# A gated delta-rule attention in a two-layer decoder: the normalisation split over three engines, ScalarE's order of copies changed, and TensorE's products of zeros left out

**Trace summary.** How to read it: one execution, slowest core, us unless ns; L and a number is a source line. 1 busy time by engine, 2 the same in 40 slices (tenths; PEclk the granted TensorE clock), 3 DMA queues, 4 the chain that set the end, 5 groups by cost and what they waited for, 6 DMA issues and landing times. The chain is left out here.

```text
span 767.4 us, 11148 instructions; the slowest of 8 cores (759.0 to 767.4 us)
## 1 busy us (share of the span) xinstructions
PE 615.7 (80%) x3720; PEld 440.0 (57%) x3720; DVE 411.5 (54%) x1276; ACT 271.7 (35%) x783; POOL 204.5 (27%) x374
## 2 busy tenths in 40 slices
PE   3999997777767757867684898789789898099997
PEld 2777775446446524744473455578555555077775
DVE  3766664778695876487612565511254575232222
ACT  1666665344224313331503564511043374021110
POOL 0243337664834646172001191000100100000000
PEclk9999998686788587768885586989876899589999
DMA  4343422653211212124006920097000000000000
GB/s 114 124 145 125 144 91 76 131 117 103 77 67 55 72 56 61 51 80 140 1 0 101 170 92 2 1 305 271 1 1 1 1 1 1 25 1 0 1 1 14
DMA packets 29075, 54.08 MB, mean 70 GB/s; under 512 B 17973, under 2 KB 19895, under 8 KB 27960
## 3 DMA queue, kind: packets, MB, share of 16 engines
q1 hardware_dynamic: 29018, 53.37, 24.6%
HBM read 50.47 MB, written 1.44 MB: 68 GB/s over the span
## 5 line engine op out<-in xcount | busy, mean ns | idle before, releaser
L552 DVE SCALAR_TENSOR_TENSOR a_acc<-bank,a_scalars,a_acc 128x254 f32<-128x254 f32 (+2 forms) x144 | 59.1, 471 | 30.5 <-ACT a_acc L968 30.2
L1125 PE MATMUL bank<-a_xnT,a_wbuf 128*128 128x256 f32 x320 | 73.7, 386 | 0.0
L1125 PEld LDWEIGHTS bank<-a_xnT,a_wbuf 128*128 128x128 f32 x320 | 61.4, 194 | 9.5 <-issue 1.5
L1161 PEld LDWEIGHTS bank<-a_head,a_beta 128*128 128x128 f32 x256 | 42.9, 246 | 5.8 <-DVE a_head L730 4.2
L2129 DVE TENSOR_TENSOR e_hidden<-e_gated,bank 128x256 f32<-128x256 f32 x28 | 11.8, 421 | 62.8 <-PE bank L2190 62.7
L1161 PE MATMUL bank<-a_head,a_beta 128*128 128x128 f32 (+3 forms) x256 | 41.4, 318 | 2.3 <-DVE a_head L730 2.1
L2145 ACT ACTIVATE e_gated<-bank 128x256 f32<-128x256 f32 x28 | 10.8, 384 | 73.1 <-PE bank L2182 70.8
L1249 PE MATMUL bank<-g_ident,a_aged 128*128 128x128 f32 x28 | 10.4, 371 | 30.3 <-DVE a_aged L654 23.7
L1200 PE MATMUL bank<-a_spread_near,a_xn 64*128 64x128 f32 (+1 forms) x128 | 27.5, 517 | 7.7 <-ACT a_xn L1027 7.6
L794 POOL TENSOR_TENSOR a_head<-a_head,a_beta 128x256 f32<-128x256 f32 x16 | 12.9, 808 | 77.3 <-ACT a_head L986 77.3
L1200 PE MATMUL bank<-g_moe_down,a_xn 64*128 64x512 f32 x64 | 21.5, 781 | 13.1 <-ACT a_xn L1032 11.6
(11 more groups left out here) (317 smaller groups left out, 1513.0 us busy)
## 6 DMA issues: line engine op xcount, KB each, us to landing
a_rows<-near_groups SPq DMA_DIRECT2D x30, 512.0 KB, 4.0
a_wbuf<-in_a_w SPq DMA_DIRECT2D x16, 640.0 KB, 4.0
w_moe_gate<-in_e_wg SPq DMA_DIRECT2D x1, 3584.0 KB, 14.3
w_moe_up<-in_e_wu SPq DMA_DIRECT2D x1, 3584.0 KB, 25.1
g_moe_down<-in_e_wd SPq DMA_DIRECT2D x1, 3584.0 KB, 34.5
a_far_dots<-in_m_codes SPq DMA_DIRECT2D x8, 384.0 KB, 4.6
w_moe_gate<-in_m_scales SPq DMA_DIRECT2D x24, 128.0 KB, 9.7
a_dots<-in_a_wo SPq DMA_DIRECT2D x1, 2048.0 KB, 10.1
```

The lines of the kernel that those rows point to most:

```text
L552: conv_step.rise(dve.scalar_tensor_tensor(acc[p][:, c, :, late:], bank[:, :, 0:T - late], scalar(h, 4 * c + j), acc[p][:, c, :, late:], AL ...
L1125: ins = pe.matmul(o, w[:, c, i * P:(i + 1) * P], xnT[:, c, :], start=(c == 0), stop=(c == KT - 1))
L1161: return pe.matmul(o, centring, rhs, start=first, stop=last)
```

**Old kernel.**

| | us |
|---|---|
| median of 3 runs (slowest core) | 770.13 |
| the runs | 769.26, 770.13, 783.38 |
| profiled execution, its own time | 769.19 |
| its span on the slowest core (core 2) | 767.4 |
| spans of all cores | 759.0 to 767.4 |
| granted TensorE clock, all cores | 0.830 to 0.838 |

**Reference program.**

```python
def step(S, xs):
    q_t, k_t, v_t, a_t, b_t = xs
    Sk = jnp.einsum('bhvk,bhk->bhv', S, k_t)
    S = a_t[..., None] * S - (b_t[..., None] * (Sk - v_t))[..., None] * k_t[:, :, None, :]
    o_t = jnp.einsum('bhvk,bhk->bhv', S, q_t)
    return (S, o_t)
...
mu = o.mean(-1, keepdims=True)
var = ((o - mu) ** 2).mean(-1, keepdims=True)
o = (o - mu) * lax.rsqrt(var + 1e-05) * ln_g + ln_b
g = jax.nn.sigmoid(x @ Wg.T).reshape(B_, T_, H, DV)
o = (o * g).reshape(B_, T_, H * DV)
return o @ Wo.T
```

**Patch.**

- `inverse_root` leaves its result in its PSUM bank `p_o`, and no longer in SBUF. `normalise` falls apart: VectorE scales a whole chunk in one operation that reads PSUM (`scale_chunk`, at x = 2 and 6), ScalarE adds the bias (`shift`), GpSimd multiplies by the gate (`gate_out`). Only the last chunk's gate stays on VectorE.
- On ScalarE the copies of a group stand first; copying out, squares and inverse root follow, at other groups than before.
- `add_zeros`, a product of the identity with zeros that adds nothing to `p_o`, is left out.
- The reduction by far keys is cut into two parts (x = 3 and x = 5), and the ageing of stored blocks goes from VectorE to GpSimd. GpSimd's preparations are made in fewer operations and in another order.
- At a block's end the two halves of the packing are signalled one by one, and half of the far products start before VectorE's copy is done.

```diff
         square = dots_flat[:, 5 * 8 * P:5 * 8 * P + CH * LANES]
-        inverse = dots_flat[:, 5 * 8 * P + CH * LANES:5 * 8 * P + 2 * CH * LANES].rearrange("p (x l) -> p x l", l=LANES)
         centring = beta[0][:, 0, :]
...
         centring_made, squared, var_psum, logged, rooted = (counts(k) for k in ("centring_made", "squared", "var_psum", "logged", "rooted"))
-        scaled, gated = counts("scaled"), counts("gated")
+        scaled, shifted, gated, gated_last = (counts(k) for k in ("scaled", "shifted", "gated", "gated_last"))
+        far_added = counts("far_added")
         out_psum, added = counts("out_psum"), counts("added")
...
             done = sum(len(blocks_turned(kk, gg)) for kk in range(BLOCKS) for gg in range(PER_BLOCK) if (kk, gg) < (k, g))
-            return done + min(k, BLOCKS - 1)
+            return done + 2 * min(k, BLOCKS - 1)

         def lifts_before(n):
...

-        def added_before(n):
-
-            return lifts_before(n) + sum(len(FAR_SLICES[x]) for k in range(1, BLOCKS) for x in range(PER_BLOCK) if PER_BLOCK * k + x < n)
+        def far_added_before(n):
+
+            return sum(len(FAR_SLICES[x]) for k in range(1, BLOCKS) for x in range(PER_BLOCK) if PER_BLOCK * k + x < n)

         def reduced_before(n):
...
                 k, x = divmod(i, PER_BLOCK)
-                count += 2 * ((x % PER_CHUNK == 2) + (x == 4) + (k > 0 and x == 0) + (k > 0 and x == 3))
+                count += 2 * ((x % PER_CHUNK == 2) + (x == 4) + (k > 0 and x in (0, 3, 5)))
             return count
...
                 far_out.wait(sp, 2 * (BLOCKS - 1))
-                reduced.wait(sp, reduced_before(PER_BLOCK * (BLOCKS - 1) + 4))
+                reduced.wait(sp, reduced_before(PER_BLOCK * (BLOCKS - 1) + 6))
                 wo_loaded.rise(sp.dma_start(wo, g.dram["a0_wo"]))
...
                     if before == 1:
-                        q_added.wait(dve, added_before(n))
+                        q_added.wait(dve, lifts_before(n))
                         q_lifted.rise(dve.tensor_tensor(wide(lifted_q[0]), near_view(1, KIND_Q), wide(inclusive), ALU.mult))
                     elif before == 2:
-                        q_added.wait(dve, added_before(n))
+                        q_added.wait(dve, lifts_before(n))
                         dve.tensor_tensor(wide(lifted_q[0]), near_view(2, KIND_Q)[:, 0:N], wide(inclusive), ALU.mult)
                         q_lifted.rise(dve.tensor_tensor(wide(lifted_q[1]), near_view(2, KIND_Q)[:, N:2 * N],
                                                         wide(since_group[f][:, N, 1:N + 1]), ALU.mult))
                     elif before == 3:
-                        q_added.wait(dve, added_before(n))
+                        q_added.wait(dve, lifts_before(n))
                         chunk_step.wait(dve, 4 * (m + 1))
...
                         reduce_by(far_keys(N, CH), since_chunk[0][:, N:CH], t0 + N, t0 + CH)
-                    if k and x == 3:
+                    if k and x in (3, 5):
+                        first, last = (CH, CH + 2 * N) if x == 3 else (CH + 2 * N, ROWS)
                         block_step.wait(dve, k)
                         reduced.wait(dve, marks[0])
-                        reduce_by(far_keys(CH, ROWS), since_block[:, 0:CH], t0 + N, t0 + N + CH)
-                        if k < BLOCKS - 1:
-                            block_done.wait(dve, k)
-                            packed_psum.wait(dve, packs_before(k - 1, PER_BLOCK) + 1)
-                            for src in range(k):
-                                if src < k - 1:
-                                    block_aged.wait(dve, 1)
-                                block_aged.rise(dve.tensor_tensor(block_u[:, src], block_u[:, src], bcast(since_block[:, CH], 2, ROWS), ALU.mult))
+                        reduce_by(far_keys(first, last), since_block[:, first - CH:last - CH], k * ROWS + first, k * ROWS + last)

...

-                def normalise(m, l0, l1):
+                def scale_chunk(m, l0=0, l1=LANES):

                     rooted.wait(dve, m + 1)
-                    part = slice(l0, l1)
-                    o = residual(m * CH, (m + 1) * CH)[:, :, part]
-                    z = lanes_g[:, part, m * CH:(m + 1) * CH].rearrange("p l x -> p x l")
-                    scaled.rise(dve.scalar_tensor_tensor(o, o, ln[:, 0:1], inverse[:, :, part], ALU.mult, ALU.mult))
-                    normals[0] += 1
-                    scaled.wait(dve, normals[0])
-                    gated.rise(dve.scalar_tensor_tensor(o, o, ln[:, 1:2], z, ALU.add, ALU.mult))
-
-                normals = [0]
+                    o = residual(m * CH, (m + 1) * CH)[:, :, l0:l1]
+                    inverse = p_o[m % 2][:, :].rearrange("p (x l) -> p x l", l=LANES)[:, :, l0:l1]
+                    scaled.rise(dve.scalar_tensor_tensor(o, o, ln[:, 0:1], inverse, ALU.mult, ALU.mult))
+
+                def gate_last(l0, l1, done):
+
+                    scaled.wait(dve, done)
+                    o = residual(T - CH, T)[:, :, l0:l1]
+                    z = lanes_g[:, l0:l1, T - CH:T].rearrange("p l x -> p x l")
+                    gated_last.rise(dve.scalar_tensor_tensor(o, o, ln[:, 1:2], z, ALU.add, ALU.mult))

...
                         wait_far_laid(dve)
-                        packed_psum.wait(dve, packs_before(k, PER_BLOCK) + 1)
+                        packed_psum.wait(dve, packs_before(k, PER_BLOCK) + 2)
                         packed_by_dve.rise(dve.tensor_copy(packed_u[0][:, 4:8], p_o[0][:, :].rearrange("p (w v) -> p w v", v=P)))
                     reduce_later(n)
...
                         weigh_rows(n + 1)
-                    if x == PER_BLOCK - 1:
-                        normalise(2 * k, 0, LANES)
-                    if k and x == PER_CHUNK - 1:
-                        normalise(2 * k - 1, 0, LANES)
+                    if x % PER_CHUNK == 2 and n > PER_CHUNK:
+                        scale_chunk(n // PER_CHUNK - 1)
                 for b in range(B):
-                    normalise(CHUNKS - 1, b * H, (b + 1) * H)
-
+                    scale_chunk(CHUNKS - 1, b * H, (b + 1) * H)
+                    gate_last(b * H, (b + 1) * H, CHUNKS + b)
                 for b in range(2):
...
                         between_step.wait(pool, 3 * m + r - 1)
-                        for g0 in range(0, PER_CHUNK, 4 // r):
-                            gs = slice(g0, g0 + 4 // r)
-                            ins = pool.tensor_tensor(
-                                between[f][:, gs, r, 0:r * LANES].rearrange("p g (i l) -> p g i l", l=LANES),
-                                between[f][:, gs, r - 1, 0:r * LANES].rearrange("p g (i l) -> p g i l", l=LANES),
-                                bcast(d[:, gs, r], 2, r), ALU.mult)
-                        between_step.rise(ins)
+                        between_step.rise(pool.tensor_tensor(
+                            between[f][:, :, r, 0:r * LANES].rearrange("p g (i l) -> p g i l", l=LANES),
+                            between[f][:, :, r - 1, 0:r * LANES].rearrange("p g (i l) -> p g i l", l=LANES),
+                            bcast(d[:, :, r], 2, r), ALU.mult))

...
                     chunk_step.wait(pool, 4 * (2 * k + 2))
-                    for t0, t1 in ((0, 4), (4, 8), (8, 12), (12, CH + 1)):
-                        ins = pool.tensor_tensor(since_block[:, t0:t1], since_chunk[1][:, t0:t1], bcast(since_chunk[0][:, CH], 1, t1 - t0), ALU.mult)
-                    block_step.rise(ins)
+                    block_step.rise(pool.tensor_tensor(since_block[:, :, :], since_chunk[1][:, :, :], bcast(since_chunk[0][:, CH], 1, CH + 1), ALU.mult))

...
                             block_done.rise(into_block(6, for_half(after[1], 2, 3)))
+
+                def age_block(k, src):
+
+                    if src == 0:
+                        packed_psum.wait(pool, packs_before(k - 1, PER_BLOCK) + 2)
+                    block_aged.rise(pool.tensor_tensor(block_u[:, src], block_u[:, src], bcast(since_block[:, CH], 2, ROWS), ALU.mult))
+
+                def gate_out(m):
+
+                    shifted.wait(pool, m + 1)
+                    o, z = (lanes[:, :, m * CH:(m + 1) * CH] for lanes in (lanes_v, lanes_g))
+                    gated.rise(pool.tensor_tensor(o, o, z, ALU.mult))

...
                         if x % PER_CHUNK == 0:
+                            prepare_group(m + 1)
+                        elif x % PER_CHUNK == 1:
+                            prepare_chunk(m + 1)
+                            if k and x == 1:
+                                prepare_block(k)
                             prepare_between(m + 1, (1, 2))
-                        elif x % PER_CHUNK == 1:
+                        elif x % PER_CHUNK == 2:
                             prepare_between(m + 1, (3,))
-                            prepare_group(m + 1)
-                        elif x % PER_CHUNK == 2:
-                            prepare_chunk(m + 1)
-                            if k and x == 2:
```

(86 more changed lines are left out.)

**Estimate beforehand.** VectorE and TensorE taking turns in the first attention's recurrence set the path. Savings of 9.7 us for each of blocks 1 and 2, 5 for block 3, 3 for block 0 (27), less two charges of 5, net 17: 753 us, range 742 to 767.

**After the run.** The kernel now needs 1.1% less time.

| | before | after |
|---|---|---|
| median us | 770.77 | 761.65 |
| ratio to before, 95% interval | | 0.9892 [0.9866, 0.9919] |
| profiled execution: span of the slowest core | 767.4 | 759.7 |
| granted clock by core | 0.830 to 0.838 | 0.803 to 0.813 |
| busy us TensorE / VectorE / ScalarE / GpSimd | 615.7 / 411.5 / 271.7 / 204.5 | 618.7 / 403.9 / 275.6 / 213.4 |

The kernel is 9.1 us faster by these medians (770.77 - 761.65), and 8.3 by the ratio; 17 us were forecast.

The account below looks back on a forecast made before the run.

Parts of the forecast that it names:

- a gain of 3 us for block 0: First attention's recurrence, block 0: its share of the 27 us saving was put at 3 us.
- the gain forecast for the block ends: Block's end: normalising partly hidden by TensorE, but packing signalled in two halves; 3 us saved.
- the 5 us charged for the clock: Cost: with the zeros gone TensorE may be granted a little less clock; 5 us charged.
- the copy's order: Block 1: ScalarE's older copy stands behind an inverse root, VectorE idles 4.36 us; copy first saves 2.7 us.
- work moved: Block 1, after the third group: half the reduction, ageing and normalising leave VectorE; 3.5 us, 1 returning at the fifth group.
- The products of zeros: They take 17.5 us in all, some ahead of a product VectorE waits for; removal saves 1.5 us a block.
- the strongest way to the other side: Without zeros the clock falls to about 0.6, TensorE's 180 us grow by 45, half on the path: about 776 us.
- The charge for GpSimd: Ageing 1,024 columns may take 3.5 us on GpSimd, a gate 2: some 24 us more there.
- The 5 us charged for VectorE's operations beside a busy GpSimd: Cost: VectorE's 288-column product took 0.77 us beside a busy GpSimd, 0.44 beside an idle one; 5 us charged.

**Why the kernel gained 9 us and not 17.**

**The main cause.** A block is eight groups of four tokens. The change shortens the fourth group of blocks 1 to 3, where 15.0, 16.2 and 13.6 us became 6.5, 6.5 and 7.7 on the slowest core: 24.2 us, of which the third groups, to which the scaling moved, took back 5.5. Two things had met there before: VectorE waited 4.36 us for a product that stood behind ScalarE's inverse root, and then did ageing, scaling and gate ahead of the next group. As means over the eight cores of one execution each, the third and fourth groups of the three blocks fell by 20.1 us, and three runs show what of it is what. With ScalarE's older copy put ahead of the inverse root, and nothing else changed in the kernel before, these groups fell by 7.9 us. With the root put back at its old group in the changed kernel they grew by 9.1, but part of that is a price the kernel before did not pay: there the scaling stood in the same group as the root and VectorE waited for it. With gate and ageing given back to VectorE in the changed kernel, they grew by 6.2. So ScalarE's order is worth about 8 us at this place and the work taken off VectorE about 6; the other 6 no run isolates. One candidate is the reduction, half of which left the fourth group: its two operations in block 1 took 1.25 and 1.39 us before and 0.74 and 0.68 after, 1.2 us less.

Less than these 20 us reached the kernel's time: block 0 alone lost 7.3, as a mean over the cores, for the reason that follows. The same holds for the parts. The order alone made the kernel before 3.5 us faster (766.6 us). The root put back made the changed kernel 13.5 (by the ratios) to 14.5 us slower, but 10.5 us of that run's growth, as a mean over the cores, stands in the seventh groups, for the same reason. Gate and ageing given back to VectorE cost only 2 us (763.7 us), within the intervals, as the block ends became 3.1 us shorter.

**The step that failed: the fifth and sixth groups of block 0.** The forecast had a gain of 3 us for block 0; it lost 6.2 (51.87 to 58.09 us), as the forecast put nothing for a wait there. The change has ScalarE square the first chunk's outputs one group earlier. The squares are written over dot products that a transfer still reads, so ScalarE waited 8.4 us for that transfer, where it had waited 2.2, and the copies of the recurrence stood behind it. With these squares in another piece of memory, and nothing else changed, the sixth group went from 11.84 to 6.34 us and the kernel from 761.7 to 755.7 us (5.9 us by the medians, 7.0 by the ratios). That is most of the 8 us between forecast and measurement, and the one part that a run isolates. It was in the code: the wait stands in `squares`, and the diff moves its call. Even without the wait block 0 took 52.7 us, 0.8 more than before, so the 3 us forecast for it were not there either. That the kernel then came within 3 us of the 753 forecast is partly luck: the gain forecast for the block ends did not come, and the 5 us charged for the clock cover only part of that.

**Copies first and work off VectorE: about right.** The forecast had, in block 1, 2.7 us for the copy's order and 3.5 us for work moved, of which 1 returned at the fifth group. Third and fourth groups together fell by 6.8 us in block 1 (8.56 less, 1.79 more), for 6.2 forecast. What returned did so at the third group, to which the scaling moved, and only 0.2 us at the fifth. The copy's order alone, in the kernel before, shortened the fourth groups of blocks 1 to 3 by 8.2 us as a mean over the cores, 2.7 a block. Of this 5.8 us were left in the mean span of a core (763.8 to 758.0 us) and 3.5 in the time of the kernel (766.6 us), which is that of its slowest core; in the profiled execution that was one on which the fourth group of block 1 shortened by only 1.0.

**The block ends: missed.** The forecast had 3 us at the ends of blocks 1 and 2; they became 0.35 and 1.9 us longer. Before, VectorE's gate and TensorE's product ended within half a microsecond of each other at the end of block 1. After, VectorE is free early and waits for the product, which TensorE makes at the low clock:

```profile
250.54 0.30 DVE L628 TENSOR_TENSOR bank<-bank,a_wbuf 128x128 f32<-128x128 f32 x1 [1.48 <-PE bank L1227]
```

The same products of block 1, on two cores of the same execution of the changed kernel, as the timelines show them:

```profile
246.78 3.69 PE L1227 MATMUL bank<-a_far_dots,a_dots 32*128 32x64 f32 x64
```

```profile
243.91 2.01 PE L1227 MATMUL bank<-a_far_dots,a_dots 32*128 32x64 f32 x64 [0.24 <-ACT a_dots L1045]
```

The windows of that block end on the first and the second of these cores, with the granted clock third from the end; the third row is the same block end in the changed kernel with the products of zeros put back, the last one in the kernel before:

```profile
236.75:250.94 14.19, 13.42 (x157) 12.48 (x156) 4.70 (x15) 1.86 (x4) 2.09 (x3) 0.50 0.14 49
```

```profile
236.91:246.39 9.48, 8.47 (x155) 7.85 (x155) 4.67 (x15) 1.86 (x4) 2.10 (x3) 0.86 0.12 41
```

```profile
237.44:246.10 8.66, 7.65 (x154) 6.98 (x153) 4.60 (x15) 1.86 (x4) 2.10 (x3) 0.94 0.11 40
```

```profile
237.02:250.86 13.84, 10.90 (x159) 9.79 (x158) 7.35 (x18) 5.07 (x7) 2.50 (x7) 0.76 0.18 58
```

At 0.86 the block end takes 9.5 us and shows the saving; at 0.50 (1.2 GHz all the time) it takes 14.2, and six of the eight cores had it so. In the kernel before it took 13.8 at 0.76. With the zeros back all eight cores took 8.6 to 9.5 us, at 0.86 to 0.97. So the new order is better here, by more than the 3 us forecast, and the low clock ate it. At the end of block 2 all eight cores of the changed kernel had 0.50, and took 19.0 to 19.4 us for 17.1 at 0.72 before (slowest core); with the zeros back, two cores had 0.91 or 0.92 there and took 13.4 and 13.5. The Trainium skill, "TensorE: Matmul & The Clock Gate", section "Part 1: The HAM clock gate", says that the gate lets all or half of the 2.4 GHz pulses through, by how busy the engine has lately been; the two rows of the product agree in kind, with a ratio of 1.84 (3.69 / 2.01).

**The products of zeros: two terms that cancel.** The forecast gave them 6 us (1.5 a block) and charged 5 for the clock. Removed alone from the kernel before they changed nothing (0.9996 [0.9979, 1.0014]), while the clock of the stretch went from 0.75 to 0.69; put back into the changed kernel they moved it by 2.3 us, within the intervals, and the clock from 0.66 to 0.72. A net of about nothing was right, and the strongest way to the other side, a clock of 0.6 and 776 us, did not happen. Without the zeros in the kernel before, each second group wins a microsecond (6.37 to 5.35) and the end of block 2 loses four (17.11 to 21.08).

**The charge for GpSimd.** I took 3.5 us for ageing a block and 2 us for a gate, from operations on 128 columns; they took 1.9 and 1.3 us:

```profile
L908 POOL TENSOR_TENSOR a_vb<-a_vb,a_gate 128x512 f32<-128x512 f32 x7 | 8.9, 1267 | 17.1 <-ACT a_vb L1079 9.9 <-DVE a_aged L654 5.2 <-DVE a_past L654 2.0
...
L902 POOL TENSOR_TENSOR a_past<-a_past,a_since_block 128x1024 f32<-128x1024 f32 x3 | 5.7, 1910 | 0.0
```

So the move added 14.6 us there, not 24 (8.9 + 5.7), and GpSimd's busy time rose by only 8.9 in all (204.5 to 213.4), as its preparations took less. VectorE was relieved of about as much: seven gates of 1.57 us and three ageings, 3.5 us together, make 14.5 us. Of this only 2 us came off the time. The run that gave the work back showed 2.7 and 4.0 us more in the fourth groups of blocks 1 and 2, and other groups shorter. Why those were shorter, for the clock or for less work of GpSimd beside VectorE, was not separated and stays open.

The 5 us charged for VectorE's operations beside a busy GpSimd were about right: four kinds of operation that the change leaves alone took 4.6 us more in all, as means over the eight cores, nearly half of it in this one (before, then after, on the slowest cores):

```profile
L728 DVE TENSOR_TENSOR a_head<-a_rows,a_aged 128x128 f32<-128x128 f32 x29 | 9.5, 328 | 0.0
```

```profile
L722 DVE TENSOR_TENSOR a_head<-a_rows,a_aged 128x128 f32<-128x128 f32 x29 | 11.6, 402 | 0.0
```

With gate and ageing given back to VectorE, half of this went away (2.3 us). How much of it reached the kernel's time no run shows.

**What to carry to other kernels.**

When a diff moves an operation to an earlier place in an engine's list, read every wait that the operation carries, in all iterations, the first one too: here one such wait, on a transfer, cost 6 of the 15 us that the change was worth without it (770.8 to 755.7). A long operation in an in-order queue (here 3.9 us of table loads, Ln and Exp) belongs in the group in which no hand-over waits behind it. And where TensorE ends a stage, price its work at the clock that this stage is granted, not at the mean. And read a group on several cores before judging an experiment by it: on the slowest core the copy's order gained 1.0 us where the mean over eight cores gained 3.3.

**What the runs showed of the hardware.**

- Cores of one execution, with the same program, got different clocks at the same place (0.50 or 0.86 at the end of block 1), and took 14.2 or 9.5 us for it; such a difference of one block end is as large as half of the gain measured here.
- TensorE's small operations that add nothing kept the clock up: 50 products of 17.5 us in all raised it by 0.06 over 247 us (0.69 without them, 0.75 with them).
- GpSimd's cost for a product is not proportional to the columns: 483 ns for 128 in the kernel before, 1267 for 512 and 1910 for 1,024 in the kernel after (three different products, so the layout may have a part in it).
- ScalarE's table loads took 1283 ns each, as the mean of 8, and each chunk needs two, one ahead of Ln and one ahead of Exp:

```profile
L1072 ACT ACT_TABLE_LOAD x8 | 10.3, 1283 | 0.1
```

The Trainium skill, "ScalarE: Activation LUTs", section "What ACT_TABLE_LOAD costs", has about 1283 ns for the load, which this trace repeats, and 1380 ns of draining besides. Here Ln ran from 202.86 to 203.52, the load from 203.54, and Exp began at 204.83: no such drain is seen, and 1.3 us a switch is what the measurement says.
